# Gate ranking, zero fills, value loads and row counts in a two-layer attention and expert kernel

**Profiler page.** How to read it: one execution, slowest core, us unless ns; L and a number is a source line. 1 busy time by engine, 2 the same in 40 slices (tenths; PEclk the granted TensorE clock), 3 DMA queues, 4 the chain that set the end, 5 groups by cost and what they waited for, 6 DMA issues and landing times. The chain is left out here.

```text
span 3112.8 us, 50366 instructions
## 1 busy us (share of the span) xinstructions
PE 2608.7 (84%) x16658; PEld 1268.6 (41%) x16658; DVE 2313.7 (74%) x5700; ACT 1575.0 (51%) x3344; POOL 715.4 (23%) x918
## 2 busy tenths in 40 slices
PE   3626999999999999882782689989999979798699
PEld 2412455444444444310551234434444434342288
DVE  4857888988868688854677688868888858583366
ACT  1413566666666666661331246546665646466411
POOL 3227110101010111576212440000000000005654
PEclk8858999999999999996996899989999989899899
DMA  7575343424342323122877733250527262623664
GB/s 250 201 251 183 106 153 126 123 91 123 106 123 91 121 91 110 57 69 70 275 252 139 160 117 50 33 79 25 94 89 128 89 121 77 114 64 117 178 186 135
DMA packets 447564, 386.28 MB, mean 124 GB/s; under 512 B 155602, under 2 KB 401011, under 8 KB 446291
## 3 DMA queue, kind: packets, MB, share of 16 engines
q1 hardware_dynamic: 434146, 347.61, 41.1%
q0 software_dynamic: 13168, 35.55, 3.5%
HBM read 245.93 MB, written 137.12 MB: 123 GB/s over the span
## 5 line engine op out<-in xcount | busy, mean ns | idle before, releaser
L1314 ACT ACTIVATE layer_probs<-layer_score 128x512 f32<-128x512 f32 (+3 forms) x2560 | 1259.8, 534 | 1025.3 <-PE layer_score L1521 920.0
L1380 DVE TENSOR_REDUCE layer_peaks<-layer_max 128x1 f32<-128x512 f32 x1536 | 968.9, 683 | 116.8 <-PE layer_max L1555 111.6
L1555 PE MATMUL layer_max<-layer_KZ,layer_QT 128*128 128x512 bf16 (+3 forms) x2560 | 804.1, 355 | 147.6 <-DMA layer_KZ<-kp 90.9
L1521 PE MATMUL layer_score<-layer_QT,layer_KZ 128*128 128x512 bf16 (+3 forms) x2560 | 811.5, 353 | 66.1 <-ACT layer_probs L1314 48.1
L1536 PE MATMUL layer_sums<-layer_probs,layer_V 128*32 128x512 f32 (+3 forms) x5120 | 581.6, 547 | 69.8 <-POOL layer_probs L1270 69.8
L1383 DVE CUSTOM_DVE_ANT_0 layer_max<-layer_max,layer_reach 128x128 f32<-128x128 f32 (+3 forms) x1024 | 481.9, 513 | 187.5 <-PE layer_max L1555 183.8
L1555 PEld LDWEIGHTS layer_max<-layer_KZ,layer_QT 128*128 128x128 bf16 x2560 | 231.0, 98 | 621.8 <-DVE layer_peaks L1380 186.8
L1270 POOL TENSOR_SCALAR_AFFINE_SELECT layer_probs<-layer_probs 128x512 f32<-128x512 f32 x256 | 163.8, 641 | 1246.1 <-ACT layer_probs L1314 1245.8
L1521 PEld LDWEIGHTS layer_score<-layer_QT,layer_KZ 128*128 128x128 bf16 x2560 | 241.4, 98 | 464.5 <-ACT layer_probs L1314 295.6
L1536 PEld LDWEIGHTS layer_sums<-layer_probs,layer_V 128*32 128x32 f32 x5120 | 116.9, 109 | 300.2 <-issue 244.5
L1623 PE MATMUL layer_work<-layer_w,layer_hT 128*128 128x256 f32 x536 | 157.8, 384 | 0.2 <-DVE layer_y L1423 0.2
(11 more groups left out here) (284 smaller groups left out, 2816.6 us busy)
## 6 DMA issues: line engine op xcount, KB each, us to landing
layer_w<-in_L_ffn_w SPq DMA_DIRECT2D x134, 512.0 KB, 4.2
layer_QT<-qp SPq DMA_DIRECT2D x48, 256.0 KB, 15.0
layer_KZ<-kp SPq DMA_DIRECT2D x48, 256.0 KB, 16.6
xs<-zeros SPq DMA_DIRECT2D x4, 2304.0 KB, 16.7
layer_eg<-in_L_ffn_experts_gate SPq DMA_DIRECT2D x72, 128.0 KB, 2.1
layer_eu<-in_L_ffn_experts_up SPq DMA_DIRECT2D x72, 128.0 KB, 2.3
layer_ed<-in_L_ffn_experts_down SPq DMA_DIRECT2D x72, 128.0 KB, 2.2
layer_slot_x<-xs SPq DMA_DIRECT2D x18, 512.0 KB, 4.6
```

Source lines behind the costliest of these rows:

```text
L1314: nc.scalar.activation(probs[:, m // 4 % QUADS, j, q0:TOK], score_b[m % SCORE_BANKS][:, q0:TOK], ACT.Exp)\
L1380: nc.vector.tensor_reduce(peaks[:, 4 * t + j, ch:ch + 1], max_b[k % MAX_BANKS][:], AX_X, ALU.max)\
L1521: nc.tensor.matmul(dst[:, q0:TOK], keys, queries, start=True, stop=True).then_inc(score_full, 1)
L1555: nc.tensor.matmul(dst[:, 0:w], queries, keys, start=True, stop=True).then_inc(peak_full, 1)
```

**Starting point.**

| | us |
|---|---|
| median of three runs (3115.96 to 3120.07) | 3118.16 |
| profiled execution's own time | 3114.55 |
| its span | 3112.8 |
| TensorE busy (84% of the span) | 2608.7 |
| VectorE busy (74%) | 2313.7 |
| ScalarE busy (51%) | 1575.0 |
| GpSimd busy (23%) | 715.4 |

**Task.**

```python
def _layernorm(x, axis=-1, eps=1e-05):
...
    dot_scores = jnp.einsum('bhtd,bhsd->bhts', q3, k3) * scale
    scores = dot_scores + geo_bias
    attn = jax.nn.softmax(scores, axis=-1)  # layer 0, causal
    out = jnp.einsum('bhts,bhsd->bhtd', attn, v)
...
    g = jax.nn.softmax(jnp.einsum('bsd,ed->bse', h_norm, router_w), axis=-1)   # layer 0, 4 experts
    top2_w, top2_idx = jax.lax.top_k(g, 2)
...
    y_ar = jnp.einsum('bhqk,bhkd->bhqd', jax.nn.softmax(scores, axis=-1), v)   # layer 1
    y_ma = jnp.einsum('bhqk,bhkd->bhqd', ma, e)
    out = merge(y_ar) @ w_proj.T + b_proj + (merge(y_ma) @ w_proj.T + b_proj)
...
    topk_probs, topk_idx = jax.lax.top_k(router_probs, TOP_K)                  # layer 1, 8 experts
    routed = jnp.einsum('eth,te->th', expert_out, coef)
    return routed.reshape(b, s, h) + shared_out
...
    x = x + _L0_attn_ref(xn, ...) + _L0_ffn_ref(xn, ...)
    xn = _layernorm(x, axis=-1)
    x = x + _L1_attn_ref(xn, ...) + _L1_ffn_ref(xn, ...)
```

**Change tried.** The zeros for the second layer's slots, four DMAs at the start of layer 0, become 36 small ones placed in its queue behind slots. The ranking of the gates moves out of the preparation and the middle stage into the layers, as a step `choose` of VectorE ahead of `route`. In layer 1 the values of a unit come in one DMA into `staged`, and GpSimd copies them into `V`; maxima use rows 0 to 95 and shifted scores rows 0 to 97 of keys and queries, so rows 98 to 127 are no longer set to zero. A unit's keys and queries, and in layer 0 its values, get queue places of their own, with waits on scores and value products. The order of every engine in the layers is arranged anew.

```diff
@@ -286,8 +284,6 @@
             with pool_e.Fori(0, S.G - 1) as it:
                 group(it, False)
             group(S.G - 1, True)
-            pool_e.wait_ge(var_ready, S.G + 1)
-            nc.gpsimd.tensor_tensor(row[1][:], row[0][:], half[:], ALU.pow).then_inc(last_rstd, 1)
...
@@ -403,20 +399,6 @@
             group(S.G - 1, True)
 
 
-            E = S.E0
-            c = Chain(dve, chain, HEAD + S.G * STEPS)
-            mu2, var2 = mv2[:, :, 0], mv2[:, :, 1]
-            c.link(nc.vector.tensor_scalar(row[0][:], var2, EPS_LN, None, ALU.add))
-            dve.sem_inc(var_ready, 1)
-            be = lambda v: v.unsqueeze(1).broadcast_to([P, S.TILES, E])
-            bt = lambda v: v.unsqueeze(2).broadcast_to([P, S.TILES, E])
-            c.link(nc.vector.tensor_tensor(big[0][:], bt(mu2), be(GB[:, 0:E]), ALU.mult))
-            c.link(nc.vector.tensor_tensor(big[1][:], rl[:], big[0][:], ALU.subtract))
-            dve.wait_ge(last_rstd, 1)
-            c.link(nc.vector.tensor_tensor(big[0][:], big[1][:], bt(row[1][:]), ALU.mult))
-            c.link(nc.vector.tensor_tensor(big[1][:], big[0][:], be(GB[:, E:2 * E]), ALU.add))
-            top_two(nc, dve, c, S.TILES, E, big, row, gate_exp, logits, keep["gate0"], keep["pick0"], True)
-
         @block.scalar
         def _(act):
...
@@ -569,6 +548,9 @@
 def attention_lanes(S, put, turns):
     m = q = 0
     for u in range(S.HG * S.B):
+        if turns > 1:
+            put("sp", "values", ("values", (u,)), 0.5, [("values", u - 1)] if u else [], ("staged", u), lands=8.0)
+            put("pool", "values", ("values", (u,)), 2.2, [("staged", u)] + ([("value", q - S.steps() - 1)] if u > 1 else []), ("values", u))
         for g in range(S.GB):
...
@@ -584,6 +566,8 @@
                 if kt >= GT * g:
                     put("pool", "causal", ("causal", (u, g, kt, q)), 1.2, after, ("causal", q))
                     after = [("causal", q)]
+                if kt == g == 0 and (u > 1 or turns > 1):
+                    after.append(("values", u))
                 if kt == 0 and q:
                     after.append(("sums", u - (g == 0), (g - 1) % S.GB))
...
@@ -593,7 +577,9 @@
             put("dve", "sums", ("turn_out", (u, g)), 0.75, [("turn_out", u, g)], ("y", u, g))
             put("sp", "store_y", ("store_y", (u, g)), 0.5, [("y", u, g)], None)
             if g == S.GB - 1 and u + 2 < S.HG * S.B:
-                put("sp", "store_y", ("pair", (u + 2,)), 3.0 if turns == 1 else 8.0, [], ("pair", u + 2), lands=3.0)
+                put("sp", "pair", ("pair", (u + 2,)), 2.5 if turns == 1 else 6.0, [("scores", m - 1)], ("pair", u + 2), lands=8.0)
+            if g == S.GB - 1 and turns == 1 and u + 2 < S.HG * S.B:
+                put("sp", "values", ("values", (u + 2,)), 0.5, [("value", q - 1)], ("values", u + 2), lands=8.0)
 
 
...
@@ -627,7 +613,8 @@
 
 def route_lanes(S, put):
     done = lambda name, n: [(name, n)] if n >= 0 else []
-    put("pe", "route", ("route", ()), 0.7, [], ("counted",))
+    put("dve", "route", ("choose", ()), 14.0, [], ("picked",))
+    put("pe", "route", ("route", ()), 0.7, [("picked",)], ("counted",))
     put("dve", "route", ("route", ()), 9.0, [("counted",)], ("routed",))
     for n in range(S.TILES):
...
@@ -660,6 +647,8 @@
                 ("out", n) if k == parts - 1 else None, frees=("slot taken", n) if k == 0 else None)
         put("act", "out", ("out", (n,)), 0.4, [("out", n)] + done("slot stored", n - 2), ("slot taken", n))
         put("sp", "store_slot", ("store_slot", (n,)), 0.5, [("slot taken", n)], ("slot stored", n), lands=2.5)
+        if n < S.S1 // 2:
+            put("sp", "fill", ("fill", (n,)), 0.5, [("turn_x", n)], None)
 
 
...
@@ -713,7 +702,7 @@
                 put("act", "down", ("down", (x, h)), 0.6, [("down", x, h)] + (done("slot stored", x - 1, h) if r else []), ("added", x, h))
                 put("sp", "store_slot", ("store_slot", (x, h)), 0.5, [("added", x, h)], ("slot stored", x, h), lands=2.5)
         if shared and e == S.KC - 1:
-            put("sp", "group", ("store_ff", (c,)), 0.5, [("added", x, 1)], ("stored_ff", c), lands=2.5)
+            put("sp", "store_ff", ("store_ff", (c,)), 0.5, [("added", x, 1)], ("stored_ff", c), lands=2.5)
 
 
...
@@ -944,7 +933,10 @@
     T = S.T
     NS = S.G * KC
     PARTS = S.F0 // P
-    NQ = S.GB * (S.GB + 1) // 2 * GT
+    NQ = S.steps()
+    E = S.E0 if stack else S.E1
+    ROWS = slice(0, P if stack else len(PRODUCTS) * HD)
+    SHIFTED = slice(0, P if stack else M_ROWS.stop)
     plan = Plan(S, layer, turns)
 
...
@@ -966,6 +958,14 @@
         inv = sb("inv", [P, GT * 4])
         y = sb("y", [P, GT, 4, HD])
         acc = sb("acc", [P, GT, C])
+        pick = sb("pick", [P, S.TILES, E])
+        if stack:
+            gate, *big = [sb(f"gate{n}", [P, S.TILES, E])[:] for n in range(6)]
+        else:
+            slot_x = [sb(f"slot_x{n}", [P, GT, C]) for n in range(2)]
+            first = [slot_x[0][:, n, :].rearrange("p (n e) -> p n e", e=E) for n in range(GT)]
+            gate, big = first[0], [first[1], keep["rl1"][:], first[2], first[3]]
+        row = [sb(f"row{n}", [P, S.TILES]) for n in range(3)]
         row_x = [sb(f"row_x{n}", [P, C]) for n in range(ROWS_RING)]
         pair_y = [sb(f"pair_y{n}", [P, 2, C]) for n in range(2)]
...
@@ -1062,6 +1063,12 @@
                 arrived = pair_in[u % 2]
                 if stack:
                     sp.dma_start(QT[u % 2][:, 0, :], d["qT0"][hg, :, rows]).then_inc(arrived, 16)
+                    if u == 0:
+                        sp.wait_ge(setup, 1)
+                        apart(sp, tick)
+                    elif u == 1:
+                        sp.wait_ge(ones_set, 2)
+                        apart(sp, tick)
                     for j in range(4):
                         slot = slice(SLOT * j, SLOT * (j + 1))
...
@@ -1080,11 +1087,11 @@
                     sp.dma_start(V[u % 2][:], d["va0"][:, b * S.TB:(b + 1) * S.TB, hg * 4 * SLOT:(hg + 1) * 4 * SLOT])\
                         .then_inc(v_in[u % 2], 16)
                 else:
-                    for j in range(4):
-                        h = hg * 4 + j
-                        sp.dma_start(V[u % 2][:, :, SLOT * j:SLOT * j + HD],
-                                     d["xn1"][b * T:(b + 1) * T, h * HD:(h + 1) * HD].rearrange("(n p) e -> p n e", p=P))\
-                            .then_inc(v_in[u % 2], 16)
+                    if u:
+                        sp.wait_ge(v_spread, u)
+                        apart(sp, tick)
+                    sp.dma_start(staged[:], d["xn1"][b * T:(b + 1) * T, hg * 4 * HD:(hg + 1) * 4 * HD].rearrange("(n p) e -> p n e", p=P))\
+                        .then_inc(v_staged, 16)
 
             def load_rows(u, g):
                 hg, b = divmod(u, S.B)
@@ -1096,23 +1103,18 @@
                 sp.dma_start(XT[c % 2][:], d[f"xnT{layer}"].rearrange("k p t -> p k t")[:, :, c * TOK:(c + 1) * TOK])\
                     .then_inc(group_in[c % 2], 16)
 
-            if stack:
-                sp.wait_ge(setup, 3)
             load_pair(0)
             if stack:
...
                 for g in range(S.GB):
                     load_rows(0, g)
+                load_values(0)
             else:
                 load_group(0)
-                sp.wait_ge(ones_set, 6)
-            load_values(0)
-            if not stack:
                 load_group(1)
             load_pair(1)
-            load_values(1)
             if stack:
+                load_values(1)
                 load_shared1(sp, a, keep)
-                fill_slots(sp, d["xs1"], keep["zeros"], filled)
             for kind, args in plan.sp:
                 if kind == "store_y":
...
@@ -1123,8 +1125,19 @@
                                  y[:].rearrange("p t h e -> p t (h e)")).then_inc(y_stored, 16)
                 elif kind == "pair":
                     u, = args
+                    sp.wait_ge(score_full, 4 * NQ * (u - 1))
+                    apart(sp, tick)
                     load_pair(u)
+                elif kind == "values":
+                    u, = args
+                    if stack:
+                        sp.wait_ge(value_done, NQ * (u - 1))
+                        apart(sp, tick)
                     load_values(u)
+                elif kind == "fill":
+                    n, = args
+                    sp.dma_start(d["xs1"][2 * n * P:2 * (n + 1) * P, :].rearrange("(n p) c -> p n c", p=P),
+                                 keep["zeros"][:].unsqueeze(1).broadcast_to([P, 2, C])).then_inc(filled, 16)
                 elif kind == "rows":
                     u, g = args
...
@@ -1233,11 +1246,13 @@
                         sp.dma_start(d["ff1"][:, n * GT:(n + 1) * GT, :], acc[:]).then_inc(ff_stored, 16)
                 elif kind == "group":
                     c, = args
+                    wait_full(sp, ("upped", KC * (c - 1) - 1))
+                    apart(sp, tick)
                     load_group(c)
```

(148 more changed lines are left out.)

13 lines of the change are left out of this document (4 added, 9 removed).

**After the run.** The edit cost 0.64% of the run time.

The changed kernel takes 3133.4 us (median of six, 3131.01 to 3137.15) against 3116.25 us for the kernel before in the same comparison: ratio 1.0064, 95% interval 1.0051 to 1.0078. It is slower by 0.6%.

What follows compares the result with a forecast made beforehand. The prediction took TensorE, busy 84% of the span, as the bound and summed cuts to its long waits: 30 + 2 + 7 + 18 + 10 = 67 us, so 3118 becomes 3051 us, range 3010 to 3095.

Steps and rivals of the forecast that it cites:

- The step that failed: Second layer's reloads: asking for keys after the last score product, not after the output store, takes off about 10 us.
- The rival that was named: Second layer: rebuilt queues put a spreading copy or load ahead of masking and row loads; near 3190 us, chance 0.08.
- First layer, 32 us forecast: First layer: 30 us from zeros leaving the start of SyncE's queue, 2 us from ranking the gates inside the layer.
- The zeros, forecast at 30 us: First layer's start: spreading SyncE's zeros over the layer takes 30 us off the first value product's 33.91 us wait.
- The gates' ranking inside the layer, forecast at 2 us: First layer: little gain, 2 us, as the stage before must land its stores and VectorE still ranks ahead of the table.
- Second layer's start, 7 + 18 us forecast: Second layer's start: loads beginning earlier gain about 7 us; values in one load bring rows and scatters forward 18 us.
- The 7 us: Second layer's start: loads no longer begin only after the ranking, so they begin about 7 us earlier.
- The 18 us: Second layer's start: one values load of 256-byte pieces replaces four of 64-byte pieces, bringing rows and scatters forward 18 us.
- Row counts: Second layer's products: 96 or 98 rows instead of 128 leave the column count unchanged; no gain booked.
- the forecast 67: Whole kernel: the summed gain of 30 + 2 + 7 + 18 + 10 = 67 us.

**Why the prediction was wrong.**

**What made the kernel slower.** Each reload of queries and keys in the second layer, twelve DMAs of 256 KB, was moved from behind a unit's last output store to ahead of it. The store then landed only behind 3 MB of loads. There is one output tile, so VectorE, which takes its work in the arranged order, stood before writing the next unit's first output: 85.4 us in six waits, against 2.2 us before. TensorE's waits for VectorE's maxima rose from 18.7 to 71.6 us, and the second layer from 1270.9 to 1327.6 us. A part of that is TensorE's clock: in the stall after the first unit the granted clock fell from 1.00 to 0.50, and it averaged 0.65 in the 8 us after it. How much of the 56.6 us this makes was not separated. Three runs show the cause. With the store alone put back ahead of the loads the kernel took 3085.58 us (ratio 0.9895 to the kernel before). With a second output tile and the loads left in front it took 3067.59 us (0.9839). The old kernel with only this move added took 3167.52 us (1.0151), and its VectorE waited 98.9 us for stores.

The Trainium skill, page "DMA: Bandwidth & Descriptors", section "Queues, rings and completion order", says that on each DMA engine descriptors are consumed in ring order. The old kernel with the move added agrees: a 128 KB store issued at 1936.65 us, in 0.35 us, landed 26.8 us later; the last load ahead of it, issued at 1936.11 us, took 27.2 us, so the two landed within 0.2 us of each other. The median store of that run landed 2.2 us after its issue.

**The step that failed.** For the reloads inside the second layer the prediction booked "keys asked for after the last score product rather than after the output store" as about 10 us gained. The gain exists: with two output tiles the waits for keys after the layer's first came to 34.4 us (76.3 less 41.9) against 42.5 us in the old kernel. The cost was put at nothing without a reason: the prediction did not ask what would then stand behind those loads and who waits for it. It counted the reload in TensorE's waits for keys alone. In its place the runs show 85.4 us of VectorE's waits for the stores behind the loads, and a second layer longer by 56.6 us.

**The rival that was named.** The prediction did say that rebuilt queues could put a load ahead of other work and end slower, but it named masking and row loads as the victims and gave 3190 us and a chance of 0.08. The kind of danger was right; the queue entry that mattered was the output store, the one that the moved load passed.

**First layer, 32 us forecast: right in sum, partly by luck.** The middle stage began 34.1 us earlier. The zeros, forecast at 30 us, brought less: with them put back at the start of the layer, in a kernel that took 3152.58 us, that point came 21.7 us later. The gates' ranking inside the layer, forecast at 2 us, brought nothing to the table of slots that it feeds, which VectorE wrote at 199.39 us against 198.85 us before; the prediction's reason, that VectorE does the same ranking ahead of the same table, held. The remaining 12 us are read from the traces and were not tried alone: 6 us from SyncE's queue, whose first load came 11.6 us earlier because it waits neither for the ranking nor for a memset, and 6 us later in the layer, where 9.0 us of TensorE's waits for reloaded keys are gone. On those reloads of the first layer the prediction had put nothing.

**Second layer's start, 7 + 18 us forecast: next to nothing came.** The first load came 33.3 us earlier than before, but the middle stage had already begun 34.1 us earlier. The 7 us are there: from VectorE's last product of that stage to the layer's first load it took 13.5 us with the ranking and 6.6 us without it. But the rest of the stage took 188.2 us against 180.4 us, which used them up. It took 184.8 to 191.1 us in the four traces without the ranking and 180.4 and 185.6 us in the two with it; why is open.

The 18 us stood on the values' four loads with 64-byte pieces, which held SyncE for 15.03 us (and 27.07 us for the second unit), as if the pieces were the reason. Now their single load was issued in 2.16 us, but the four row loads right behind it took 37.20 us to issue, with the DMA engines busy for 99% of the layer's first 68 us. They stand behind the queries and keys of two units (6 MB), and the values' four loads had stood behind those of one and then of two; what part the pieces had was not tried. The first rows landed 64.7 us after the layer's first load, against 71.5 us before. Then GpSimd first made its two copies of values, of which the second waited 4.38 us for its load, so the first scatter came at 71.0 us, against 72.3 us. The prediction had these copies off the path; here the scatter stood behind them.

**Row counts: as forecast, no effect.** In the second layer, between 1800 and 2200 us, the maxima's product of 512 columns took 387 ns with 96 rows and 385 ns with 128, and that of the shifted scores 390 ns with 98 and 384 ns with 128. The granted clock there was 0.95 in the changed kernel and 0.97 before.

**What was left of the gain.** With the second tile the same change is worth 54 us (3067.59 against 3121.84), of which 33 us lie before the middle stage and 17 us in the second layer (1254.1 against 1270.9). That is 13 us short of the forecast 67. A second tile in the old kernel was not tried; VectorE waited 2.2 us for its stores there, so about that much is my estimate of what the tile alone could be worth.

**What to carry to other kernels.**

When a load is moved forward in a queue, list the entries that it passes and ask for each who waits for it to land; a small store of a single-buffered tile behind a large reload stops the engine that fills the tile. The cheap remedy is a second tile: it kept the early loads and beat the old order (3067.59 against 3085.58 us). Here a wait of 2.2 us in the old trace became 85.4 us when one queue entry moved, so a short wait may be short only in the present order.

**What the runs showed of the hardware that was not expected.**

The issue itself can block. After fourteen DMAs issued within 7 us, SyncE needed 24 us for the next one, a 128 KB store whose issue usually takes 0.33 us (median), so everything behind it in that queue waits as well. Three of the six stores that VectorE waited for in the changed kernel were held so, for 24.06, 25.01 and 22.05 us. Two were issued in 0.35 us or less, and the last, with a wait of 7.22 us, stood in the queue behind a load of expert weights that was itself held for 23.74 us. The following view of the output tile in the changed kernel gives the minimum, median and maximum of the issue in ns.

```profile
L1124 SPq DMA_DIRECT2D y<-layer_y x64: 319/332/25012, 238.1 to 2952.6; - x64
```

In the old kernel with the reloads moved ahead, the store was issued in 0.35 us at the same place and landed late instead, up to 26.8 us after its issue. VectorE waited either way.
